# The attend product of linear attention on four quarters of the array, and a loop of four groups written out

**Trace summary.** How to read it: one execution, slowest core, us unless ns; L and a number is a source line. 1 busy time by engine, 2 the same in 40 slices (tenths; PEclk the granted TensorE clock), 3 DMA queues, 4 the chain that set the end, 5 groups by cost and what they waited for, 6 DMA issues and landing times. The chain is left out here.

```text
span 1430.6 us, 27688 instructions
## 1 busy us (share of the span) xinstructions
PE 1371.1 (96%) x10673; PEld 1115.8 (78%) x10711; DVE 956.8 (67%) x1787; ACT 557.5 (39%) x967; POOL 185.5 (13%) x230
## 2 busy tenths in 40 slices
PE   6999999999999999999999999999669999999997
PEld 5888999899889989988999998999645555555553
DVE  5457556655755665575567557666558888898984
ACT  3442433342233224223323422332126565655554
POOL 1000000000000000000000000000034444444441
PEclk9999999999999999999999999999879999999999
DMA  5242233312112131311213131211261111111110
GB/s 163 73 152 72 72 95 107 107 50 72 52 55 68 55 91 30 92 50 58 65 57 91 41 81 50 56 50 44 60 230 45 45 66 44 66 44 65 45 37 22
DMA packets 89845, 100.78 MB, mean 70 GB/s; under 512 B 30673, under 2 KB 55793, under 8 KB 89617
## 3 DMA queue, kind: packets, MB, share of 16 engines
q1 hardware_dynamic: 89456, 98.77, 22.9%
q10 hardware_dynamic: 288, 0.52, 0.2%
HBM read 79.87 MB, written 19.40 MB: 69 GB/s over the span
## 5 line engine op out<-in xcount | busy, mean ns | idle before, releaser
L1331 PE MATMUL fbank<-wgvT,hT 128*128 128x512 bf16 x775 | 182.4, 383 | 5.6 <-DVE u L1202 2.5
L686 DVE TENSOR_TENSOR vones<-bank,bv_bc 128x512 f32<-128x512 f32 (+1 forms) x96 | 66.3, 691 | 176.8 <-PE bank L757 176.8
L755 PE MATMUL bank<-ctxT_hi,wkT_hi 128*128 128x362 f32 x512 | 175.0, 342 | 9.0 <-issue 5.8
L756 PE MATMUL bank<-ctxT_lo,wkT_hi 128*128 128x362 f32 x512 | 170.6, 333 | 0.0
L757 PE MATMUL bank<-ctxT_hi,wkT_lo 128*128 128x362 f32 x512 | 170.1, 332 | 0.0
L755 PE MATMUL bank<-wvT_hi,ctxT_hi 128*128 128x512 f32 (+1 forms) x384 | 160.1, 417 | 4.1 <-DVE kT_lo L671 2.6
L1331 PEld LDWEIGHTS fbank<-wgvT,hT 128*128 128x128 bf16 x800 | 73.9, 99 | 99.9 <-issue 11.5
L756 PE MATMUL bank<-wvT_lo,ctxT_hi 128*128 128x512 f32 (+1 forms) x384 | 151.6, 395 | 0.0
L757 PE MATMUL bank<-wvT_hi,ctxT_lo 128*128 128x512 f32 (+1 forms) x384 | 151.3, 394 | 0.0
L517 ACT ACTIVATE kT_hi<-bank,bias_col 128x361 fp32r<-128x361 f32 x128 | 71.8, 563 | 188.9 <-PE bank L757 188.9
L671 DVE SCALAR_TENSOR_TENSOR kT_lo<-bank,bias_col,kT_hi 128x361 fp32r<-128x361 f32 x128 | 72.8, 591 | 101.0 <-ACT kT_hi L517 100.4
(11 more groups left out here) (154 smaller groups left out, 2655.5 us busy)
## 6 DMA issues: line engine op xcount, KB each, us to landing
ctx_nat<-in_ctx SPq DMA_DIRECT2D x32, 512.0 KB, 5.1
w_stage<-in_L_ffn_w_gv SPq DMA_DIRECT2D x32, 512.0 KB, 4.6
w_stage<-in_L_ffn_w_out SPq DMA_DIRECT2D x16, 512.0 KB, 4.5
ctx_nat<-in_ctx SPq DMA_DIRECT2D x32, 210.0 KB, 5.6
x_nat<-in_x SPq DMA_DIRECT2D x8, 800.0 KB
attn_scratch<-attn_sb SPq DMA_DIRECT2D x32, 200.0 KB, 3.0
w_stage<-attn_scratch SPq DMA_DIRECT2D x25, 256.0 KB, 2.9
w_stage<-in_x SPq DMA_DIRECT2D x25, 256.0 KB, 3.0
```

The lines of the kernel that those rows point to most:

```text
L686: nc.vector.tensor_tensor(vones[0:n, j, HD:HD + NH * HD], m_bank(("v", r, j))[0:n, :], bv_bc[0:n, :], ALU.add).then_inc(v_ok, 1)
L755: nc.tensor.matmul(out_, lh, rh, start=(k == 0), stop=False)
L756: nc.tensor.matmul(out_, lh, rl, start=False, stop=False)
L1331: last = nc.tensor.matmul(bank[GV[j % 2][w]][:], hT[:, c, :], wgvT[:, c, w * HID + j * 512:w * HID + (j + 1) * 512], start=(c == 0), stop= ...
```

**Timings so far.**

- median of 3 runs: 1433.02 us (1429.95 to 1433.95)
- profiled execution: own time, span: 1432.31 us, 1430.6 us
- busy in the span: PE, PEld, DVE, ACT, POOL: 96%, 78%, 67%, 39%, 13%
- PE busy in 400 to 700 us: 295.22 us
- PE busy in 1000 to 1110 us (the end of attention, the start of the feed-forward): 86.92 us
- granted clock in 400 to 700 us, in 1000 to 1110 us: 0.99, 0.89

**Computes.**

```python
# x (32, 100, 512), ctx (32, 361, 512), 16 heads of HD = 32, FD = 64 features per head
q_prime = relu(einsum('bhnd,fd->bhnf', q, Wqf))
k_prime = relu(einsum('bhnd,fd->bhnf', k, Wkf)) * mask
kv = einsum('bhnf,bhne->bhfe', k_prime, v)            # 64 x 32 per head
qkv = einsum('bhmf,bhfe->bhme', q_prime, kv)          # the attend product
qk_sum = einsum('bhmf,bhf->bhm', q_prime, k_prime.sum(axis=2))[..., None]
attn = qkv / (qk_sum + 1e-08)
x = x + tanh(g_xattn) * (attn @ Wo.T + bo)            # q from layernorm(x); k, v from ctx
x = x + tanh(g_ffn) * ffn(layernorm(x))               # quantized gated feed-forward
```

**Change tried.** The zero-padded block diagonal is gone. ScalarE copies the whole key-value bank as it stands into `kv_sb` (64 columns for each of 8 pairs, the two heads of a pair in the two halves of the partitions). Each head then has a product of its own, 64 features by 64 columns, 16 in place of 8 per batch: heads `q` = 0 and 1 read the upper and lower 64 partitions, and `s` says whether the result goes to the upper or lower 64 partitions of bank `w`. In bank 1 the halves are swapped against bank 0, so four products in a row use the four quarters of the array. The denominators are copied in four pieces of 32 partitions by 400 columns, one reciprocal of 128 x 400 takes the place of two of 128 x 200, and four multiplies of 32 x 400 that of four of 64 x 200. One count covers both attend banks where there were two. The loop over the four middle groups is straight code, and the first transposes of a group wait for the banks that they use to be emptied, not for the block diagonal of an earlier batch.

```diff
...
@@ -139,10 +139,10 @@
             qT = sb("qT", [P, NP, GQ], F32R)
             qmap = sb("qmap", [P, NP, GQ])
-            kvbd = sb("kvbd", [P, NP, P])
-            recip = sb("recip", [P, 2, 2, SQ])
-
-            mask_nat = recip[0:B].rearrange("p a b t -> p (a b t)")[:, 0:SK]
+            kv_sb = sb("kv_sb", [P, NP, 2 * HD])
+            recip = sb("recip", [P, KC * SQ])
+
+            mask_nat = recip[0:B, 0:SK]
             fmap_nat = attn_sb[0:FD].rearrange("p a c t -> p (a c t)")[:, 0:2 * P].rearrange("p (i d) -> p i d", i=2)
             ternb = sb("ternb", [P, WC], BF16)
             w_tile = sb("w_tile", [P, 2, WC], BF16)
...
@@ -233,7 +233,7 @@
                 for g in range(SUM_GROUPS):
                     group(g, "sum")
                 yield
-                with eng.Fori(SUM_GROUPS, GV_GROUPS) as g:
+                for g in range(SUM_GROUPS, GV_GROUPS):
                     group(g, "gv")
                 for g in range(GV_GROUPS, NG - 1):
                     group(g, "out")
...
@@ -271,11 +271,21 @@
                 lo, apart = (0, HD + h * HD) if ones_first else (HD + h * HD, NH * HD - h * HD)
                 return bass.AP(vones, (j * VROW + lo), [[NT * VROW, n], [apart, 2], [1, HD]])
-            def block_diagonal(q):
-
-                src = bank[KV_BANK][q * FD:(q + 1) * FD, :].rearrange("f (p a e) -> f p a e", a=2, e=HD)
-                dst = kvbd[q * FD:(q + 1) * FD, :, :].rearrange("f p (a u e) -> f p a u e", a=2, u=2)[:, :, :, q, :]
-                return dst, src
+            def modes(g):
+                return "sum" if g < SUM_GROUPS else "gv" if g < GV_GROUPS else "out" if g < NG - 1 else "last"
+
+            def value_rows(w, s):
+
+                return slice(s * FD + w * HD, s * FD + (w + 1) * HD)
+
+            def den_rows(w, s):
+
+                return slice(s * FD + (1 - w) * HD, s * FD + (2 - w) * HD)
+
+            def head_rows(w, s):
+
+                k = 2 + (1 - s) if w else s
+                return slice(k * HD, (k + 1) * HD)
             with nc.Block() as block:
                 @block.sync
...
@@ -466,22 +475,20 @@
                                              t_bank(mode, ("x", 0, c))[:].rearrange("p (c t) -> p c t", c=KC)[:, :, 0:SQ],
                                              ACT.Copy).then_inc(x_hi, 1)
-                    def kv_blocks(b):
+                    def kv_copy(b):
                         act.wait_ge(kv_mm, b + 1)
-                        dst, src = block_diagonal(0)
-                        nc.scalar.activation(dst, src, ACT.Copy).then_inc(kvbd_top, 1)
+                        nc.scalar.activation(kv_sb[:].rearrange("f p e -> f (p e)"), bank[KV_BANK][:], ACT.Copy).then_inc(kv_ok, 1)
                     def denominators(b):
                         for w in range(2):
-                            act.wait_ge(attn_mm, 2 * b + w + 1)
-                            if not (isinstance(b, int) and b == 0):
+                            act.wait_ge(attn_mm, b + 1)
+                            if b:
                                 act.wait_ge(attn_ok, 4 * b - 2 + 2 * w)
-                            src = bank[ATTN_BANKS[w]][:, 0:4 * SQ].rearrange("p (j q t) -> p q j t", q=2, t=SQ)
-                            for q in range(2):
-                                to, frm = slice(q * FD, (q + 1) * FD), slice((1 - q) * FD, (2 - q) * FD)
-                                last = nc.scalar.activation(recip[to, w, :, :], src[frm, q, :, :], ACT.Copy, bias=DEN_EPS)
-                            last.then_inc(den_ok, 1)
+                            for s in range(2):
+                                last = nc.scalar.activation(recip[value_rows(w, s), :], bank[ATTN_BANKS[w]][den_rows(w, s), 0:KC * SQ],
+                                                            ACT.Copy, bias=DEN_EPS)
+                        last.then_inc(den_ok, 1)
                     def weights(g, mode, r):
                         if mode == "sum":
...
@@ -632,25 +639,19 @@
                         nc.vector.tensor_tensor(lo, t_bank(mode, ("x", 0, c))[:].rearrange("p (c t) -> p c t", c=KC)[:, :, 0:SQ],
                                                 hi.bitcast(F32), ALU.subtract).then_inc(x_lo, 1)
-                    def kv_blocks(b):
-                        dve.wait_ge(kv_mm, b + 1)
-                        dst, src = block_diagonal(1)
-                        nc.vector.tensor_copy(dst, src).then_inc(kvbd_bot, 1)
-
                     def attn_out(g, r):
                         b, par = g * GB + r - 1, (r - 1) % 2
-                        if not (isinstance(g, int) and (g == 0 and r < 3)):
+                        if b >= 2:
                             dve.wait_ge(attn_st[par], (g * (GB // 2) + (r - 1 - par) // 2) * 16)
+                        dve.wait_ge(den_ok, b + 1)
+                        nc.vector.reciprocal(recip[:], recip[:]).then_inc(recip_ok, 1)
+                        dve.wait_ge(recip_ok, b + 1)
                         for w in range(2):
-                            dve.wait_ge(den_ok, 2 * b + w + 1)
-                            nc.vector.reciprocal(recip[:, w, :, :], recip[:, w, :, :]).then_inc(recip_ok, 1)
-                            dve.wait_ge(recip_ok, 2 * b + w + 1)
-                            src = bank[ATTN_BANKS[w]][:, 0:4 * SQ].rearrange("p (j q t) -> p q j t", q=2, t=SQ)
-                            for q in range(2):
-                                rows = slice(q * FD, (q + 1) * FD)
-                                nc.vector.tensor_tensor(attn_sb[rows, par, 2 * w:2 * w + 2, :], src[rows, q, :, :],
-                                                        recip[rows, w, :, :], ALU.mult).then_inc(attn_ok, 1)
+                            for s in range(2):
+                                nc.vector.tensor_tensor(attn_sb[head_rows(w, s), par, :, :].rearrange("p c t -> p (c t)"),
+                                                        bank[ATTN_BANKS[w]][value_rows(w, s), 0:KC * SQ], recip[value_rows(w, s), :],
+                                                        ALU.mult).then_inc(attn_ok, 1)
                     def ternary(g, mode, r):
...
@@ -805,8 +803,8 @@
                             wait_emptied(pe, T_RING[mode], 2, g, job)
                         elif not (isinstance(g, int) and g == 0):
-                            pe.wait_ge(kvbd_top, g * GB - 1)
-                            pe.wait_ge(kvbd_bot, g * GB - 1)
+                            kind, r, i = T_RING[modes(g - 1)][T_RING[mode].index(job) - 2]
+                            pe.wait_ge(*EMPTIED[kind](g - 1, r, i))
                         return t_bank(mode, job)
                     def m_take(g, job):
...
@@ -857,16 +855,18 @@
                     def attend(b, r):
-                        pe.wait_ge(kvbd_top, b + 1)
-                        pe.wait_ge(kvbd_bot, b + 1)
-                        if not (isinstance(b, int) and b == 0):
+                        pe.wait_ge(kv_ok, b + 1)
+                        if b:
                             pe.wait_ge(attn_ok, 4 * b)
-                        for p in range(NP):
-                            w, i = divmod(p, NP // 2)
-                            last = nc.tensor.matmul(bank[ATTN_BANKS[w]][:, i * SQ:(i + 1) * SQ], kvbd[:, p, :],
-                                                    qmap[:, p, r * SQ:(r + 1) * SQ], start=True, stop=True)
-                            if i == NP // 2 - 1:
-                                last.then_inc(attn_mm, 1)
+                        for i in range(KC):
+                            for w in range(2):
+                                for q in range(2):
+                                    s = 1 - q if w else q
+                                    feats = slice(q * FD, (q + 1) * FD)
+                                    last = nc.tensor.matmul(bank[ATTN_BANKS[w]][s * FD:(s + 1) * FD, i * SQ:(i + 1) * SQ],
+                                                            kv_sb[feats, 2 * i + w, :], qmap[feats, 2 * i + w, r * SQ:(r + 1) * SQ],
+                                                            start=True, stop=True)
+                        last.then_inc(attn_mm, 1)
                     def keys(g, r, m):
...
```

More of the change, by code:

```diff
@@ L169, in flamingo_gated_layer @@
             wsum_mm, w_t = sem("wsum_mm"), sem("w_t")
-            ctx_hi, x_hi, kt_hi, qt_hi, qmap_ok, kvbd_top = (sem(n) for n in (
-                "ctx_hi", "x_hi", "kt_hi", "qt_hi", "qmap_ok", "kvbd_top"))
+            ctx_hi, x_hi, kt_hi, qt_hi, qmap_ok, kv_ok = (sem(n) for n in (
+                "ctx_hi", "x_hi", "kt_hi", "qt_hi", "qmap_ok", "kv_ok"))
             den_ok, asum_ok, ternb_ok, w_ok, tanh_ok = (sem(n) for n in ("den_ok", "asum_ok", "ternb_ok", "w_ok", "tanh_ok"))
-            ctx_lo, x_lo, kt_lo, qt_lo, v_ok, kmap_ok, kvbd_bot, attn_ok, ln_step, xhat_ok, recip_ok = (
-                sem(n) for n in ("ctx_lo", "x_lo", "kt_lo", "qt_lo", "v_ok", "kmap_ok", "kvbd_bot",
```

(15 more changed lines are left out.)

**After the run.** Change in run time: +1.7%.

The changed kernel takes 1455.41 us (median of 4 runs, 1454.8 to 1458.15) against 1432.01 us of the kernel before (4 runs, 1429.95 to 1433.95): a ratio of 1.0166, 95% interval 1.0145 to 1.0188, slower by 23 us where 33 us less were forecast. The profiled execution took 1455.88 us.

The account below looks back on a forecast made before the run. TensorE was taken to set the pace for the whole attention stage. From 1433 us, 29.5 for quarter products and 5.8 for back edges came off and 2 for the stage's end was added: 1400 us, range 1390 to 1424.

Parts of the forecast that it names:

- only shifts: Off TensorE behind attend: block copy goes (0.7 us per batch), VectorE's multiplies about 1 us more, covered by a batch's keys.
- Attend on four quarters: Attend product on TensorE: 512 quarter-array products, four at once, fall from 61.6 to near 32 us, 29 to 30 less.
- Straight code: Loop over the middle groups: unrolling removes three back edges, the three TensorE gaps put down to issue, 5.8 us together.
- The end of the stage: Last batch's exposed chain: one long reciprocal of about 2.8 us instead of two of 1.4 in a pipeline, some 2 us.

**Why the prediction was wrong.**

**The step that failed: that the off-TensorE work "only shifts", with about 1 us more in VectorE's multiplies, because the next batch's keys cover it.** VectorE's list behind attend was already as long as the cover in one batch of each group of four: the fourth, since the layer norm for the next group runs on VectorE just before it takes the low parts of that batch's keys (what their rounded copies leave over). Until the first of these is done, the bank that TensorE needs for the values isn't free. From attend's end to the values TensorE had 10.9 us of keys and key-value products. VectorE needed 4.4 us for the batch's reciprocals and multiplies, 6.2 us for the layer norm and 0.7 us for the first low part of the keys, 11.3 us. The trace of the kernel before says so in one row of TensorE's waits, which the forecast left out (total us, times, longest):

```profile
PE bank L755 <- DVE kT_lo L671: 2.6, 7, 0.4
```

Seven waits of 0.4 us are not slack with a little noise: they mark a chain with no slack left, so what is added to it is lost. The change added 2.8 us (7.25 from attend's end to VectorE's last multiply, against 4.4), and the seven waits grew to 21.4 us in all, by 2.7 each.

**The main cause of the slowdown is that longer hand-off from attend to ScalarE and VectorE, not the quarter products.** The old kernel passed the two attend banks on one by one, so ScalarE's copies of the first ran beside the products of the second. The changed one passes both at once, with one reciprocal of 400 columns and pieces on 32 partitions. Joining the hand-off alone, with the old full-array products and straight code, took 1445.46 us against 1423.03 without it. Taking the reciprocal out of the changed kernel brought 1455.41 down to 1408.8. Moving the layer norm behind the low parts of the keys, with all else as changed, brought it to 1425.54, so the quarter products and the straight code don't cost the time. But neither did the changed kernel with the layer norm moved beat the straight code alone (1423.03): what the quarters gain, the longer hand-off still takes away in the other batches.

Of the 2.8 us, the traces put 1.3 on joining the hand-off (VectorE's last multiply ends 5.7 us after attend with this alone), 0.7 on ScalarE's copies in pieces of 32 partitions (the reciprocal starts 2.2 us after attend's end, 1.5 with the old pieces) and 0.8 on VectorE's multiplies in such pieces (2.38 us a batch against 1.55). The forecast had only the last of these for every batch. The narrower pieces were not run by themselves.

**The clock was left out.** In five of these seven batches (the fourth of a group, behind a layer norm) the granted clock stood at 0.50, the 1.2 GHz level, after TensorE's wait of 3.1 us, and the values' products took 11.3 us more in all. In the other two it stayed at 1.00 after the same wait; why is open. With the joined hand-off alone the waits were up to 1.7 us and these products took the same 290 us as before, so there the waits cost only themselves. The Trainium skill's "TensorE: Matmul & The Clock Gate" (Part 1) describes such a fall to half clock after idling; the 0.50 in those five agrees.

**Attend on four quarters: right, and its worth mis-sized.** The forecast took it from 61.6 to about 32 us by overlap of four; it measured 29.4. The Trainium skill's "TensorEngine Tiling (Array Packing)", section Key Properties, says that different tiles work in parallel, and the trace agrees: 1024 records in 29.4 us are 29 ns each, against 120 ns for a full-array record of the same 100 columns. But the busy time of attend overlaps its neighbours, and the path shortened by less than the busy time. From the start of attend to the next keys it was 1.70 us before and 0.85 after, and the trace shows 31 issue gaps ahead of attend, 4.8 us in all (0.15 each). What is left is seen in a group's third batch, where nothing waits: 0.71 us off the batch's time (27.26 to 26.55), some 23 us over 32 batches and not 29.5.

**Straight code: right, and under-sized.** Three back edges were priced by TensorE's three gaps, 5.8 us. Straight code alone gained 9.3 us, from 1432.31 to 1423.03. A group's first batch took 41.15, 40.14 and 41.2 us behind the three back edges, and 37.66 in straight code, 9.5 us in all. The gaps are 6.4 of it: from the start of attend to the next keys it was 3.7, 4.1 and 3.7 us, and 1.70 in straight code. The rest is clock again: behind the first and the third back edge the granted clock was 0.50 and 0.58 over 3 us, and behind the second, whose gap was the longest, it stayed at 1.00. Another 2.0 us went in the first batch behind the loop's entry.

**The end of the stage: right, and 1 us too small.** The time from the last batch but one's attend to the last attend grew by 3.0 us (9.45 to 12.43), where 2 us were allowed for the end.

Against straight code alone, the batches of the changed kernel add up, by their place in the group: +23.8 us in the seven fourth ones behind a layer norm, +9.0 in the first, +3.1 in the second, +2.8 before the last attend, -5.8 in the third, -0.7 in the last fourth, 32.2 us in all. These are the two profiled executions, which took 1455.88 and 1420.62 us, 35.3 apart; the other 3 us lie before the first attend and behind the last. The first ones wait for VectorE's low parts of x, from which the queries come (9.7 us), and these waits went with the reciprocal. The second ones wait for ScalarE's copies of the query maps (7.1 us), which stand behind its copies of the denominators; without the reciprocal this wait stayed at 7.0.

**What to carry to other kernels.**

Before a busy engine is made faster, look for short waits that repeat once per round on the same releaser: here seven waits of 0.4 us showed a chain with no slack, and what lengthened it went straight to the end, though VectorE was busy for only 67% of the span. A split hand-off lets the consumer start on the first half; giving it up cost 22.4 us here. When a layout change takes the split away, count the consumer's start, not only its work. The Trainium skill's "TensorEngine Tiling (Array Packing)", section PSUM Bottleneck, warns that tiling speeds up TensorE but not the copies out of PSUM. Here the trace agrees: attend took 1.0 us less per batch, and the way out of PSUM ended 2.8 us later.

**What was not expected of the hardware.**

Narrow pieces cost more than wide ones of the same area: a multiply of 32 x 400 took 570 ns and one of 64 x 200 took 364, both of 12,800 elements, and ScalarE's copies went from 332 to 496 ns with the same shapes, while one reciprocal of 400 columns (2653 ns) cost a little less than two of 200 (1403 each). The four quarters kept 29 ns a record, a quarter of the 120 of a full-array record, although the two row halves write the same bank in turn, each to its own 64 partitions.
